# Reordering the pieces of a pipelined transformer step and of a slot attention

**Trace summary.** One profiled execution on the slowest core, in us unless ns is written; L12 is line 12 of the kernel. 1 busy time (PEld: TensorE's weight loads), 2 busy tenths in 40 slices (PEclk: granted clock), 3 DMA queues, 4 the chain that ended last, 5 costly groups with the idle time before them and its releaser, 6 DMA issues. The chain is left out here.

```text
span 3014.5 us, 56295 instructions
## 1 busy us (share of the span) xinstructions
PE 2659.2 (88%) x15462; PEld 1198.6 (40%) x15463; DVE 2061.6 (68%) x5179; ACT 1652.2 (55%) x2918; POOL 676.9 (22%) x903
## 2 busy tenths in 40 slices
PE   5658847899999999999999999999999999996698
PEld 3435521234334343343433434334343343332276
DVE  7762346577777877778777787777877778753345
ACT  4642201456666666666566665666656666664244
POOL 4532221122221212212122121221212212111000
PEclk9878955899999999999999999999999999998789
DMA  0003121121222212222122221222212122111000
GB/s 34 1 15 123 61 83 43 43 61 45 72 65 57 75 40 72 62 60 70 45 72 57 65 68 47 72 56 66 64 50 72 52 70 59 50 30 29 11 11 25
DMA packets 82611, 162.13 MB, mean 54 GB/s; under 512 B 28374, under 2 KB 69170, under 8 KB 76754
## 3 DMA queue, kind: packets, MB, share of 16 engines
q1 hardware_dynamic: 81298, 156.49, 18.7%
q0 software_dynamic: 1024, 2.10, 0.2%
HBM read 119.95 MB, written 36.25 MB: 52 GB/s over the span
## 5 line engine op out<-in xcount | busy, mean ns | idle before, releaser
L1241 ACT ACTIVATE tf_probs<-tf_s_ps 128x512 f32<-128x512 f32 x2016 | 1120.8, 596 | 640.0 <-PE tf_s_ps L1152 428.8
L1328 DVE TENSOR_REDUCE tf_neg_maxM<-tf_m_ps 128x1 f32<-128x512 f32 x1536 | 981.7, 682 | 242.0 <-PE tf_m_ps L1124 236.0
L1152 PE MATMUL tf_s_ps<-tf_q_hat,tf_k_hat 76*128 76x512 bf16 x1536 | 552.8, 392 | 52.0 <-ACT tf_probs L1241 39.6
L1124 PE MATMUL tf_m_ps<-tf_k_hat,tf_q_hat 73*128 73x512 bf16 x1536 | 526.1, 396 | 71.1 <-issue 33.1
L1178 PE MATMUL tf_o_ps<-tf_probs,tf_v_aug 128*9 128x512 f32 x3072 | 404.4, 605 | 1.7 <-ACT tf_probs L1241 0.5
L1336 DVE TENSOR_REDUCE tf_neg_maxC<-tf_m_ps 128x3 f32<-128x480 f32 (+2 forms) x552 | 307.5, 611 | 61.6 <-PE tf_m_ps L1135 59.4
L1152 PEld LDWEIGHTS tf_s_ps<-tf_q_hat,tf_k_hat 76*128 76x128 bf16 x1536 | 144.5, 98 | 417.5 <-ACT tf_probs L1241 331.2
L1124 PEld LDWEIGHTS tf_m_ps<-tf_k_hat,tf_q_hat 73*128 73x128 bf16 x1536 | 144.6, 99 | 381.1 <-DVE tf_neg_maxM L1328 199.3
L1253 ACT ACTIVATE tf_o_sb<-tf_o_ps 128x512 f32<-128x512 f32 x192 | 114.6, 597 | 168.3 <-PE tf_o_ps L1188 147.2
L883 POOL TENSOR_TENSOR tf_roped<-tf_own,tf_partner 128x512 f32<-128x512 f32 (+1 forms) x96 | 103.8, 1081 | 419.6 <-DVE tf_partner L1311 419.0
L1135 PE MATMUL tf_m_ps<-tf_ck_hat,tf_cq_hat 73*128 73x160 bf16 x1536 | 173.2, 238 | 19.8 <-DVE tf_neg_maxC L1336 13.6
(11 more groups left out here) (349 smaller groups left out, 3530.6 us busy)
## 6 DMA issues: line engine op xcount, KB each, us to landing
tf_q_hat<-tf_q_rows SPq DMA_DIRECT2D x24, 1152.0 KB
tf_k_hat<-tf_k_rows SPq DMA_DIRECT2D x72, 384.0 KB
tf_cq_hat<-tf_cq_rows SPq DMA_DIRECT2D x24, 1152.0 KB
tf_q_rows<-tf_parts_q SPq DMA_DIRECT2D x24, 384.0 KB, 2.5
tf_k_rows<-tf_parts_k SPq DMA_DIRECT2D x24, 384.0 KB, 2.5
tf_cq_rows<-tf_parts_cq SPq DMA_DIRECT2D x24, 384.0 KB, 2.5
tf_ck_hat<-tf_ck_rows SPq DMA_DIRECT2D x72, 120.0 KB
moe_w_in<-in_m_in_dram SPq DMA_DIRECT2D x8, 512.0 KB, 6.9
```

Of the source, the lines that this page charges most:

```text
L1124: mm(m_banks[st.bank_of("M", piece)][:, :], q_hat[b][0:ROWS_MAX, head, q * P:(q + 1) * P], k_hat[b][0:ROWS_MAX, head, :], start=True, stop ...
L1152: last = mm(out[:, :], k_hat[b][0:ROWS_ALL, head, kt * P:(kt + 1) * P], q_hat[b][0:ROWS_ALL, head, :], start=True, stop=True)
L1241: nc.scalar.activation(probs[c % PROBS][:, :], s_banks[st.bank_of("S", piece)][:, :], ACT.Exp)\
L1328: nc.vector.tensor_reduce(neg_max["M"][:, piece[2]:piece[2] + 1], m_banks[st.bank_of("M", piece)][:, :], AX.X, ALU.max, negate=True).then_ ...
```

**Old kernel.**

- time, median of 3: 3015.44 us
- the profiled execution's time, its span: 3016.25 us, 3014.5 us
- TensorE busy: 2659.2 us (88%)
- VectorE busy: 2061.6 us (68%)
- ScalarE busy: 1652.2 us (55%)
- GpSimd busy: 676.9 us (22%)
- granted TensorE clock, mean: 0.934
- exponentials of the self and cross scores: 2016 x 596 ns
- row maxima of the self scores on VectorE: 1536 x 682 ns
- matmuls of self scores, of self maxima: 1536 x 392 ns, 1536 x 396 ns

**Computes.**

```python
# block 1, D = 128; k and v come from the context, slots = mu + exp(logsig) * ln(x)
for _ in range(3):
    prev = slots
    q = _ln(slots, lnq_g, lnq_b) @ wq + bq
    attn = softmax(einsum('bnd,bkd->bnk', k, q) / scale, axis=-1) + EPS_ATTN
    attn = attn / sum(attn, axis=1)
    slots = einsum('bnk,bnd->bkd', attn, v) @ wu + bu + prev
    h = _ln(slots, lnm_g, lnm_b) @ w1 + b1
    slots = gelu(h) @ w2 + b2 + slots
    slots = _ln(slots + x_cls[:, None, :], lnp_g, lnp_b)
# block 3
for i in range(6):
    xn = _adaln(x, noise_emb, n1_w[i], n1_b[i])
    q, k, v = split(xn @ qkv_w[i].T, 3)                    # q, k with rope
    x = x + _attn(q, k, v, src_mask) @ so_w[i].T
    xn = _adaln(x, noise_emb, n2_w[i], n2_b[i])
    q = _rope(xn @ cq_w[i].T)                              # cross attention, 154 context rows
    x = x + _attn(q, _rope(context @ ck_w[i].T), context @ cv_w[i].T, ctx_mask) @ co_w[i].T
    xn = _adaln(x, noise_emb, n3_w[i], n3_b[i])
    x = x + gelu(xn @ f1_w[i].T + f1_b[i]) @ f2_w[i].T + f2_b[i]
```

**Patch.** Both sequences are replaced by permutations of themselves. In `ORDER` all pieces stay and their places change. In `SLOT_ORDER` some applies also change between `ap` and `aq`, and some gains between `gp` and `gd` (11 applies on VectorE become 12, six gains on VectorE become five).

```diff
--- before.py
+++ after.py
@@ -77,18 +77,18 @@
 
 
 SLOT_ORDER = """
-    sta00 sta01 apa00 tq00 sta02 apa01 qy00 tq01 sc00 sta03 qy01 mx00 ex00 sc01 aqa03 apa02 sh00 mx01 tq02 pv00
-    qy02 sc02 ex01 up00 stb00 sh01 mx02 apb00 ex02 pv01 tm00 up01 stb01 hd00 tq03 sh02 ot00 ad00 aqb01 pv02
-    stc00 qy03 tm01 up02 sc03 apc00 mx03 gp00 sta10 hd01 ex03 aqa10 sh03 ot01 pv03 stb02 ad01 stc01 tq10 qy10
-    aqc01 up03 sc10 apb02 gp01 mx10 tm02 ex10 hd02 stb03 sta11 aqb03 sh10 ot02 ad02 pv10 stc02 aqa11 tm03 tq11
-    hd03 up10 aqc02 stb10 qy11 ot03 ad03 stc03 sc11 aqb10 gd02 sta12 mx11 tm10 apa12 aqc03 hd10 ot10 gp03 ex11
-    ad10 tq12 sta13 qy12 sh11 pv11 sc12 stc10 up11 aqa13 mx12 tq13 stb11 qy13 ex12 apc10 gp10 sc13 mx13 ex13
-    aqb11 sh12 pv12 tm11 sta20 sh13 up12 stb12 pv13 up13 aqa20 hd11 tq20 ot11 aqb12 stb13 ad11 stc11 qy20 apc11
-    tm12 hd12 sc20 aqb13 ot12 mx20 gp11 ad12 stc12 sta21 tm13 hd13 ot13 apc12 ad13 ex20 aqa21 stc13 gd12 tq21
-    aqc13 qy21 sta22 sh20 gd13 aqa22 sc21 mx21 tq22 ex21 sta23 qy22 sh21 pv20 up20 sc22 aqa23 mx22 tq23 ex22
-    stb20 pv21 up21 sh22 qy23 sc23 aqb20 mx23 stb21 ex23 tm20 sh23 pv22 pv23 aqb21 up22 stb22 hd20 tm21 up23
-    ot20 stb23 ad20 aqb22 apb23 hd21 tm22 ot21 ad21 stc20 stc21 tm23 hd22 hd23 ot22 ad22 aqc20 aqc21 stc22 ot23
-    ad23 aqc22 stc23 gd20 aqc23 gd22 gd23 gp21
+    sta00 aqa00 sta02 tq00 sta01 apa02 apa01 tq02 qy00 tq01 sc00 sta03 aqa03 mx00 qy02 ex00 qy01 tq03 sc02 sc01
+    sh00 mx02 ex02 qy03 mx01 ex01 sh02 pv00 up00 stb00 aqb00 pv02 sc03 sh01 pv01 tm00 up02 mx03 hd00 up01 stb01
+    stb02 ot00 ex03 apb01 aqb02 ad00 tm01 stc00 hd01 sh03 apc00 tm02 gd00 sta10 ot01 hd02 ad01 pv03 stc01 aqa10
+    up03 ot02 ad02 stc02 tq10 qy10 aqc01 stb03 sc10 gp01 mx10 aqc02 ex10 apb03 gp02 tm03 sta11 hd03 sh10 pv10
+    ot03 sta12 apa11 aqa12 tq11 qy11 up10 stb10 tq12 aqb10 ad03 sc11 stc03 tm10 apc03 gp03 qy12 mx11 hd10 sta13
+    ex11 aqa13 ot10 ad10 sh11 sc12 mx12 pv11 ex12 tq13 stc10 qy13 up11 stb11 aqc10 sc13 sh12 pv12 mx13 gp10
+    aqb11 ex13 tm11 up12 hd11 stb12 sh13 sta20 aqb12 pv13 tm12 up13 ot11 stb13 hd12 aqa20 ad11 stc11 ot12 aqb13
+    tq20 ad12 stc12 tm13 apc11 qy20 gd11 aqc12 sta21 sc20 gp12 mx20 hd13 ex20 apa21 ot13 tq21 qy21 sc21 ad13
+    stc13 sta22 sh20 aqc13 apa22 gp13 pv20 mx21 tq22 sta23 ex21 up20 qy22 sh21 aqa23 sc22 mx22 tq23 stb20 pv21
+    ex22 qy23 sh22 sc23 up21 aqb20 mx23 tm20 stb21 ex23 aqb21 sh23 pv22 hd20 up22 pv23 stb22 tm21 up23 ot20
+    aqb22 hd21 tm22 stb23 ad20 ot21 apb23 ad21 stc20 hd22 tm23 ot22 stc21 hd23 ad22 aqc20 ot23 stc22 aqc21 ad23
+    stc23 apc22 gd21 aqc23 gp23 gd22 gd20
 """
 SLOT_PLAN = [(word[:-2], int(word[-2]), int(word[-1])) for word in SLOT_ORDER.split()]
 SLOT_CHANNELS = {"L": ("tq", "qy", "tm", "hd"), "W": ("sc", "pv", "ot"), "ST": ("sta", "stb", "stc"),
@@ -590,13 +590,13 @@
 
 
 ORDER = """
-    M S C.attT M S C.ck S C.proj S*2 M*2 S*2 A.weights M C.stats M C.ckr M C.apply PV S*3 M*2 S*2 PV S M S C.lnT
-    S PV M*2 C.q C.qr S M*2 S*3 M*2 S M C.send_k E.attT OC M PV M*2 S*2 E.proj E.stats M S*2 PV S M*2 S*2
-    E.apply S PV M*2 E.bias S*2 PV S M S M*2 E.lnT C.cv S*2 M*2 N S M S*2 E.up0 M PV E.up1 CM*5 E.up2 CM*2 E.up3
-    CM OC CM*2 E.down CM S A.stats S PV S*2 CM M PV CM C.send_q S M S CM*2 S CM S CM S*2 CM S CM*2 A.apply S
-    PV*2 M S N CM A.lnT S*2 M*2 A.q OC S CM*2 S M PV S A.qr S*2 M C.maxT C.weights E.weights M*2 S*2 A.k S*2 PV
-    M S A.kr S*2 M*3 A.send_q PV M*2 DS M DS PV M DS M*2 OC M DS*2 M*2 DS N M DS*2 A.send_k DPV M DOC DS
-    R.read_q M DS N DS M*3 DS*2 DOC DPV DS M*3 DS DN M DS DOC DPV R.read_k M.maxT DS DN DS*3 DN DPV DOC A.v DN
+    S M C.attT M*2 S*2 C.proj S*2 M C.ck C.stats S M*2 C.ckr S*2 PV S A.weights C.apply S PV M*2 S*3 C.lnT M*3
+    S*2 M C.q C.qr S*2 PV M*3 PV S*2 M*2 E.attT S M*2 S OC M E.proj S*2 E.stats M*2 S PV S*2 M E.apply S N S
+    C.cv S PV C.send_k PV S M*2 S E.lnT M*2 S*2 M E.up0 M S*2 M*2 E.bias M S E.up1 CM*3 PV CM*3 E.up2 CM*2 E.up3
+    CM*2 S*2 OC E.down CM S M CM S A.stats PV M S*2 PV S CM C.send_q S CM*3 A.apply S*2 CM*2 S CM S PV E.weights
+    S*2 CM PV OC A.lnT M*3 S*2 CM A.q CM S PV S M S A.qr S CM S M*2 S C.maxT M S*2 N S A.send_q M PV S A.k S M
+    A.kr M*2 S M A.send_k PV DS R.read_q DS M*3 N DS PV OC M*2 C.weights M DS*2 N DS M R.read_k M*2 DS*2 DPV M
+    DS M DS M DS M*2 DOC M DS*2 DPV DS*2 M DOC M*2 DN DS*2 DOC DPV M.maxT DS*3 DN*2 DOC DPV A.v DN
 """
 SERIES = {"S": ("B", "scores"), "DS": ("D", "scores"), "M": ("M", "max"), "CM": ("C", "max"), "PV": ("B", "pv"),
           "DPV": ("D", "pv"), "OC": ("B", "copy"), "DOC": ("D", "copy"), "N": ("B", "norm"), "DN": ("D", "norm")}
```

**Forecast.** The prediction took TensorE to bound the loop, busy 474.9 of 500 us. Its terms summed as 3015 - 10 (cross maxima) + 7 (row maxima) - 2 (other interleavings) - 2 (slot attention) = 3008 us, range 2980 to 3038 us.

**Outcome.** The edit saved 0.94% of the run time.

The kernel with the new sequences took 2985.87 us (median of 4 runs, 2983.2 to 2986.25) against 3013.77 us of the kernel before on the same chips: ratio 0.9906, 95% interval 0.9888 to 0.9923, 0.94% faster. The profiled execution's span fell from 3014.5 to 2984.2 us, 30.3 us.

What follows compares the result with a forecast made beforehand.

Steps and rivals of the forecast that it cites:

- I take 0.4 us a step from this, 10 us over 24 steps.: Cross maxima beside the up-projections: a PV piece in their run gives VectorE time, gaining 10 us.
- The other interleavings I take as even, with a gain of 2 us.: Reorderings elsewhere in the transformer's steps: roughly neutral for TensorE's waits, together gaining 2 us.
- I charge 0.3 us a step, 7 us: Turn of the row maxima: about 0.9 us less TensorE work behind it to cover the transfers, losing 7 us.
- With small gains in its rounds I take 2 us: Slot attention, alone on the path: tail falls from 9.0 to 8.3 us, with small gains in rounds, 2 us gained.
- A step lasts about 84 us.: Transformer step in the loop: about 84 us long, roughly 4 us of it idle and open to gain or loss.
- The way to the other side: Late row-maxima transfers (0.9 us a step) and clogged banks (0.3 us) cost 29 us against 10 gained: 3034 us; slower 0.27.

**Why the prediction was right, and which steps were wrong.**

The prediction said 3008 us, faster with a chance of 0.42, and a range of 2980 to 3038 us; measured were 2985.87 us. The direction and the range held, the size did not: 7 us were forecast and 28 came. Every term of the sum had the right sign and was too small. That the time fell into the range, 6 us above its lower end, is in part luck: in the full steps a gain of 47.7 us and a loss of 34.1 us nearly cancelled, where gains of 12 us and a loss of 7 us had been forecast.

- **Main cause.** The new sequence spreads TensorE's requests to VectorE and ScalarE over the step. The largest single part is beside the up-projections, where TensorE computes cross maxima (the row maxima of the cross scores) into three PSUM banks that VectorE has to empty: one PV product (probabilities times values) now stands in the middle of six of them and gives VectorE the time. With this product put back ahead of the six and all else new, the kernel took 3020.31 us, 34.4 us more, and the whole gain was gone; some 26 us of that are the waits of this place, the rest is about what TensorE's longer time at 1.2 GHz costs. With the whole middle stretch of the step (pieces 44 to 114 of 247, the up-projections among them) in the old order it took 3029.52 us, 43.7 us more. The old sequence had five of these maxima in a row, and the place accounts for some 19 of the 33.7 us that the middle stretch gained in 20 full steps.
- **"I take 0.4 us a step from this, 10 us over 24 steps."** This is the gain from the PV product among the cross maxima. The mechanism was right and its term mis-sized. I took it from the idle time that the profile lists before the matmuls, 8.3 us over what I took for 18 steps and what are some 16. Measured from piece to piece, the cross maxima of that stretch took 0.94 us a step less than before the change, and the waits of that row of pieces differ by 1.13 us a step with and without the product among six. Short gaps hide in the busy time of a matmul.
- **"The other interleavings I take as even, with a gain of 2 us."** The term was far too small. The first 44 pieces of a full step took 12.9 us less over 20 steps, and the self scores and self maxima of the middle stretch some 14 us less. The self scores' waits for ScalarE that the profile lists fell from 23.0 to 13.0 us between 1000 and 2500 us, most of it in the middle stretch; in the first 44 pieces they are 9.5 us over 20 steps in both traces, so what was gained there is in gaps too short to be listed.
- **"I charge 0.3 us a step, 7 us"** for the row maxima of the self scores: TensorE turns them, they go through transfers, and the next step's first scores wait for the transfers, which now have less work to hide behind. The mechanism was right and the term too small. In the steps without a jump of the loop the seam, from the start of a step's last piece to the next step's first, grew by about 1.5 us each (0.92 to 2.46 us), and the wait before the first scores rose from 1.8 to 22.2 us between 1000 and 2500 us. The work behind the turn was misread too: three normalising turns stand there in both sequences, so only a scores matmul and a maximum are gone, 0.44 us and not 0.9. Besides, the transfers landed later, 4.0 us (median) and at most 6.6 us behind their issue, against 3.7 and 4.9 us; from the turn to the next scores it took 8.11 us instead of 7.42 us. With the last stretch of the step (pieces 132 to 246) put back the kernel took 2954.8 us, 31 us less than the changed kernel, so the change gave back more than it kept. It was not only the seam: 15.3 of 26.0 us lie there, the rest in waits inside the stretch, where the small cross scores alone had waited 9.9 us for ScalarE.
- **"With small gains in its rounds I take 2 us"** for the slot attention. Mis-sized: with its old sequence put back the kernel took 2995.24 us, 9.4 us more, and in the trace of the changed kernel the transformer started 6.4 us earlier than before. The tail has 0.7 us less work by its instructions, and in the traces the time from the slot attention's last matmul to its end fell by 0.8 us, from 10.4 to 9.6 us; the rest came in its rounds, whose last matmul ended 5.6 us earlier.
- **"A step lasts about 84 us."** It lasts about 94 us. The idle and hidden time of a step, measured against each kind of piece's usual spacing at 2.4 GHz, is nearer to 12 us than to 4. This is the error behind the small terms: with 12 us of waits in a step, a reordering can win or lose much more than I allowed it.
- **The way to the other side** (3034 us, by late transfers at the full 0.9 us a step) named the true loss, which was larger than that, but it did not weigh it against a gain of some 48 us.

What stays open: which of the first 44 pieces gain and why, as no run took this stretch alone, and why the transfers of the row maxima land later. No run combined the new middle with an earlier end of the self maxima.

**What to carry to other kernels.**

When a sequence of pieces is shared by in-order engines, count requests against buffers: six maxima in a row into three banks waited three times for their reader, n into b would wait n - b times. A long product from another chain belongs inside such a run, provided that nobody waits for that product (the same move in the old sequence cost 67 us). Judge an order stretch by stretch, cutting where two sequences have done the same pieces; here the best kernel was neither of the two, but the new first half with the old end. Before moving one link of a chain (last maximum, reduction, turn, transfer, scores), look at what it would wait for: here the turn two pieces earlier shortened the seams by 17.5 us and lengthened the rest by 21.8 us.

**What the runs showed of the hardware.**

- **The clock fell behind waits of TensorE.** Stretches at 1.2 GHz between 700 and 2600 us sum, in the trace, to 27.2 us before the change, 34.0 us after it, 54.4 us with the PV product ahead of the run, 64.6 us with the old middle stretch and 88.4 us with the product moved in the old sequence. They begin behind a wait. In the kernel before this happened only behind the four jumps of the loop, waits of 3.1 to 3.7 us; in the kernel after also five times behind a wait for the row maxima's transfers, and four of these were of 1.9 to 2.3 us. With the product moved in the old sequence most of it stands behind the 2.2 us waits at the up-projections. These windows of the kernel with the PV product ahead of the run show one case (busy times, then the clock as a share of 2.4 GHz):

```profile
1050.00:1056.00 6.00, 3.01 (x25) 1.57 (x21) 0.68 (x3) 1.19 (x2) 0.00 (x0) 0.99 0.38 100
1056.00:1062.60 6.60, 6.60 (x23) 4.57 (x23) 2.87 (x5) 3.33 (x6) 0.00 (x0) 0.50 0.01 5
```

  TensorE was busy for 3.01 of 6 us across the loop's jump, and then ran at 1.2 GHz for 6.6 us. The cost can be read from the six kernels that share the new first 44 pieces, where nearly all of their time at 1.2 GHz in the full steps lies. In four of them, over 20 full steps, these pieces took 314.0 us with 24.6 us at 1.2 GHz (turn earlier), 319.2 us with 34.1 us (kernel after), 326.9 us with 53.7 us (PV product ahead of the run) and 330.8 us with 61.9 us (old middle stretch). That is about 0.45 us lost for each us at 1.2 GHz, so the 20.4 us more with the PV product ahead of the run cost some 9 us, about what its 34.4 us exceed 26 us by. This is an estimate from one trace of each kernel; no run held the clock still.
- **A table load has no tail here.** ScalarE's timeline of the kernel after, beside the up-projections:

```profile
1177.49 1.28 ACT L1259 ACT_TABLE_LOAD   x1
1178.79 1.27 ACT L1259 ACTIVATE tf_hid<-tf_l_ps,tf_f_b 128x512 f32<-128x512 f32 x2
```

  The GELU starts 0.02 us behind the end of the load. The Trainium skill, page "ScalarE: Activation LUTs", section "What ACT_TABLE_LOAD costs", gives 1283 ns for the load and 1380 ns of drain with it. The first agrees with the 1.28 us; of the second these rows show nothing, and the measurement decides for this kernel.
- **Moving one of 247 pieces changed the time by 34 us in one sequence and by 67 us in the other**, both slower, though each step's work stayed the same.
